# Two score units ahead of the last query tile, with that tile's norm worked out inside the first attention group

**Profile.** How to read it: one execution, slowest core, us unless ns; L and a number is a source line. 1 busy time by engine, 2 the same in 40 slices (tenths; PEclk the granted TensorE clock), 3 DMA queues, 4 the chain that set the end, 5 groups by cost and what they waited for, 6 DMA issues and landing times.

```text
span 609.8 us, 10483 instructions
## 1 busy us (share of the span) xinstructions
PE 589.3 (97%) x3022; PEld 286.5 (47%) x3024; DVE 447.9 (73%) x1072; ACT 402.6 (66%) x1116; POOL 276.9 (45%) x218
## 2 busy tenths in 40 slices
PE   9999999999999999998899999979999999999996
PEld 6455444444444444443345445434544444446542
DVE  5898976566667787877799999969998455647532
ACT  5888335555554777778999999969998244444100
POOL 0490014244420355555988878858887000002442
PEclk9999999999999999999999999989999999999999
DMA  8921103344411289895999999999999667441211
GB/s 302 405 94 69 70 1 134 126 172 172 172 40 64 42 204 215 180 229 99 188 177 183 188 181 190 196 193 184 180 192 178 180 241 271 169 180 70 87 54 70
DMA packets 181086, 96.70 MB, mean 159 GB/s; under 512 B 170544, under 2 KB 171696, under 8 KB 177200
## 3 DMA queue, kind: packets, MB, share of 16 engines
q1 hardware_dynamic: 179504, 91.95, 62.1%
q0 software_dynamic: 960, 3.15, 1.5%
q10 hardware_dynamic: 576, 1.05, 0.5%
HBM read 52.08 MB, written 2.10 MB: 89 GB/s over the span
## 4 chain that ended last, share of the span: by engine, by line
PE 78%; DVE 9%; ACT 6%; issue 3%; DMA 2%; POOL 1%; SPq 0%; DVEq 0%
PE bank L1358 72%; ACT arena L786 3%; DMA arena<-arena 2%; PE bank L1590 2%; ACT arena L781 2%; PE bank L1389 1%; DVE arena L1208 1%; PE bank L1705 1%; DVE ln_st L863 1%; PE bank L1376 1%; DVE arena L1012 1%; DVE arena L869 1%; DVE arena L876 1%; POOL arena L500 1%; PE bank L1368 1%
## 5 line engine op out<-in xcount | busy, mean ns | idle before, releaser
L1358 PE MATMUL bank<-arena 128*128 128x512 f16 (+1 forms) x2436 | 540.4, 380 | 11.8 <-DMA arena<-arena 5.2
L1358 PEld LDWEIGHTS bank<-arena 128*128 128x128 f16 (+1 forms) x2436 | 236.3, 98 | 293.5 <-issue 14.9
L500 POOL TENSOR_TENSOR arena<-arena 128x512 f16<-128x512 f32 x128 | 149.8, 1171 | 35.0 <-ACT arena L781 29.8
L1208 DVE CUSTOM_DVE_ANT_0 arena<-bank,arena 128x512 f32<-128x512 f32 x128 | 87.9, 687 | 14.9 <-PE bank L1358 10.1
L786 ACT ACTIVATE arena<-arena,lift 128x512 f32<-128x512 f32 x128 | 91.5, 715 | 5.2 <-DVE lift L1211 3.3
L859 DVE SCALAR_TENSOR_TENSOR arena<-arena 128x512 f16<-128x512 f32 (+1 forms) x104 | 72.8, 750 | 29.6 <-ACT arena L545 28.8
L781 ACT ACTIVATE arena<-arena 128x512 f16<-128x512 f32 x128 | 78.8, 616 | 2.3 <-DMA arena<-arena 2.3
L545 ACT ACTIVATE arena<-arena 128x512 f16<-128x512 f32 (+1 forms) x100 | 55.8, 616 | 35.3 <-DMA arena<-in_stream 18.5
L490 POOL TENSOR_TENSOR arena<-arena 128x512 f16<-128x512 f32 x32 | 45.1, 1408 | 65.0 <-DVE arena L1127 65.0
L565 ACT ACTIVATE bank<-bank 128x128 f32<-128x128 f32 x192 | 50.5, 263 | 19.5 <-PE bank L1358 16.7
L513 POOL TENSOR_TENSOR arena<-arena 128x512 f16<-128x512 f32 x4 | 4.6, 1160 | 92.6 <-ACT arena L827 87.8
(11 more groups left out here) (155 smaller groups left out, 484.0 us busy)
## 6 DMA issues: line engine op xcount, KB each, us to landing
arena<-in_stream SPq DMA_DIRECT2D x28, 1024.0 KB, 5.0
arena<-in_ffn_scale SPq DMA_DIRECT2D x11, 768.0 KB, 4.7
arena<-in_ffn_int SPq DMA_DIRECT2D x11, 512.0 KB, 3.3
arena<-arena SPq DMA_TRANSPOSE x160, 3.4
arena<-in_nat SPq DMA_DIRECT2D x2, 1024.0 KB, 9.2
arena<-in_stream ACTq DMA_DIRECT2D x4, 256.0 KB, 5.8
arena<-in_x SPq DMA_DIRECT2D x1, 1024.0 KB, 7.7
x_rows<-arena SPq DMA_DIRECT2D x4, 256.0 KB, 2.0
```

The lines of the kernel that those rows point to most:

```text
L500: nc.gpsimd.tensor_tensor(p_nat[u][:, S2:2 * S2], xn[:, (u + 2) % 4, :], p_nat[u][:, 0:S2], ALU.subtract).then_inc(p_lo, 1)
L1208: nc.vector.tensor_tensor_reduce(xn[:, (u + 2) % 4, :], bank[u % 4][:], mask[:, u % 2, :], -1.0, BIG, ALU.add, ALU.min, nmax[:, u % 4, 0:1 ...
L1358: mm = nc.tensor.matmul(out_ap, w, m, start=start and n == 0, stop=stop and n == 3 * len(pairs) - 1, skip_group_check=True)
```

**Timings so far.**

| | before |
|---|---|
| time, median of 3 runs | 611.29 us (610.24 to 611.3) |
| the profiled execution: its time / its span | 611.56 us / 609.8 us |
| TensorE busy (matmul) | 589.3 us, 97% |
| VectorE / ScalarE / GpSimd busy | 447.9 / 402.6 / 276.9 us |
| mean granted clock of TensorE | 0.995 |
| chain of waits: share of TensorE | 78% |

**Computes.**

```python
x = x + L0_xattn(layernorm(x), ctx)            # fake-quantised matmul
x = x + L0_ffn(layernorm(x), int4 weights)     # SwiGLU, hidden 1376
# the part that the change touches: 32 query heads, 8 key/value heads, head size 128
h = layernorm(x)                               # 512 tokens (2 x 256), 512 wide
q = rmsnorm(h @ q_proj_w.T, q_norm_w)          # per head
k = rmsnorm(ctx @ k_proj_w.T, k_norm_w)        # 512 context rows per batch entry
v = ctx @ v_proj_w.T
p = softmax(q @ k.T / sqrt(128) + mask)
x = x + (p @ v) @ o_proj_w.T
x = x + L1_ffn(layernorm(x))                   # top-1 of 8 experts
```

**Modification.** TensorE issues scores 0 and 1 of group 0 before the last query tile's projection instead of after it. VectorE and ScalarE leave that tile out of the query loop and deal with it inside group 0: ScalarE takes its squares after exponential 0; VectorE takes the reciprocal root by a shifted-integer start and three Newton steps (12 small instructions in all) after maximum 3, and the norm and high part after maximum 4; GpSimd takes its low part after that of unit 5; its transpose is issued after that of unit 6. It has a buffer of its own (`late_unit`, `late_nat`). The table of the exponential is loaded after the root of tile 2. The four pieces of the first output weight, cut beside the tiles of the last group, are spread 1, 1, 2 instead of 2, 1, 1, 0. TensorE's loop over the middle query groups is one turn shorter, and the last two groups are written out.

```diff
--- before.py
+++ after.py
@@ -133,6 +133,7 @@
         q_nat = [at(112 + 2 * s, 2 * D, F16) for s in range(4)]
         wq_hi = [at(188 + 8 * s, ITEM, F16) for s in range(2)]
         wq_lo = [at(192 + 8 * s, ITEM, F16) for s in range(2)]
+        late_unit, late_nat = at(20, D, F32), at(16, 2 * D, F16)
         p_nat = [at(kib, 2 * S2, F16) for kib in (96, 98, 100, 102, 112, 114, 116, 118)]
         pT = [at(kib, 2 * KT * 512, F16).rearrange("p (x n) -> p x n", x=2 * KT) for kib in (88, 188, 196, 16)]
 
@@ -185,6 +186,7 @@
         psum_p = sb("psum_p", [P, 8], F32)
         inv_p = sb("inv_p", [P, 8], F32)
         inv_row = sb("inv_row", [P, 512], F32)
+        newton = sb("newton", [P, REP], F32)
         top = sb("top", [P, T], F32)
         first = sb("first", [P, T], F32)
 
@@ -380,13 +382,13 @@
 
             sp.wait_ge(w2_scaled, HT - 1)
             sp.dma_start(mask, mask_in.rearrange("(q p) n -> p q n", p=P)).then_inc(mask_loaded, 16)
-            def turn_q(kv, t):
+            def turn_q(kv, t, source=None):
                 m = 4 * kv + t
                 sp.wait_ge(q_cut_lo, m + 1)
                 base = (2 * kv + t // QT) * (2 * REP * S)
                 heads = q_all[:, bass.ds(base, 2 * REP * S)].rearrange("p (x n) -> p x n", x=2 * REP)
-                sp.dma_start_transpose(heads[:, :, (t % QT) * P:(t % QT + 1) * P], q_nat[t]).then_inc(
-                    q_landed[t], 16)
+                sp.dma_start_transpose(heads[:, :, (t % QT) * P:(t % QT + 1) * P],
+                                       q_nat[t] if source is None else source).then_inc(q_landed[t], 16)
 
             def q_group(kv, par):
                 if not (isinstance(kv, int) and kv == KV - 1):
@@ -400,7 +402,8 @@
                 q_group(2 * m, 0)
                 q_group(2 * m + 1, 1)
             q_group(6, 0)
-            q_group(7, 1)
+            for t in range(T - 1):
+                turn_q(KV - 1, t)
 
 
             def turn_p(g, par, u):
@@ -416,7 +419,11 @@
                     sp.wait_ge(scored, 64)
                     sp.dma_start(late, stream[WO + 1]).then_inc(ring_in[1], 16)
                 for u in range(8):
+                    if g == 1 and u == 4:
+                        sp.wait_ge(q_landed[T - 1], 16 * KV)
                     turn_p(g, g % 2, u)
+                    if g == 0 and u == 6:
+                        turn_q(KV - 1, T - 1, late_nat)
 
             sp.wait_ge(pv_done, 2 * G - 3)
             load_item(WO + 2, 0)
@@ -484,15 +491,16 @@
             scale_w2(HT - 1, 0)
 
 
-            def q_lo_part(kv, t):
+            def q_lo_part(kv, t, unit, nat):
                 m = 4 * kv + t
                 pool.wait_ge(q_cut_hi, m + 1)
-                nc.gpsimd.tensor_tensor(q_nat[t][:, D:2 * D], xn[:, t % 2, :], q_nat[t][:, 0:D],
-                                        ALU.subtract).then_inc(q_cut_lo, 1)
-
-            with pool.Fori(0, KV) as kv:
+                nc.gpsimd.tensor_tensor(nat[:, D:2 * D], unit, nat[:, 0:D], ALU.subtract).then_inc(q_cut_lo, 1)
+
+            with pool.Fori(0, KV - 1) as kv:
                 for t in range(T):
-                    q_lo_part(kv, t)
+                    q_lo_part(kv, t, xn[:, t % 2, :], q_nat[t])
+            for t in range(T - 1):
+                q_lo_part(KV - 1, t, xn[:, t % 2, :], q_nat[t])
 
 
             def p_lo_part(k, u):
@@ -502,6 +510,8 @@
 
             for k in range(8 * G):
                 p_lo_part(k, k % 8)
+                if k == 5:
+                    q_lo_part(KV - 1, T - 1, late_unit, late_nat)
 
 
             for t in range(T):
@@ -557,7 +567,7 @@
                                          bank[TURN_BANKS[stage][t]][:].rearrange("p (c n) -> p c n", c=C),
                                          ACT.Copy).then_inc(xT_cut_hi, 1)
 
-            def norm_square(n, par, square, source, bias=eps, scale=1.0 / HD):
+            def norm_square(n, par, square, source, bias=eps, scale=1.0 / HD, root=True):
 
                 act.wait_ge(n_proj, n + 1)
                 wait(act, n_inv, n - 1)
@@ -565,6 +575,8 @@
                     nc.scalar.activation(square[:, h * HD:(h + 1) * HD], source[:, h * HD:(h + 1) * HD],
                                          ACT.Square, scale=1.0 / W_SCALE,
                                          accum_out=sumsq[:, par, h:h + 1]).then_inc(n_square, 1)
+                if not root:
+                    return
                 act.wait_ge(n_square, REP * (n + 1))
                 nc.scalar.activation(rms[:, par, :], sumsq[:, par, :], ACT.Sqrt, bias=bias[:],
                                      scale=scale).then_inc(n_rms, 1)
@@ -731,8 +743,9 @@
                     q_cut(j - 8, j - 8)
 
 
-            def q_square_of(kv, t):
-                norm_square(16 + 4 * kv + t, t % 2, bank[2 + t % 2], bank[Q_BANKS[t]], eps_q, Q_SCALE / HD)
+            def q_square_of(kv, t, root=True):
+                norm_square(16 + 4 * kv + t, t % 2, bank[2 + t % 2] if root else bank[7], bank[Q_BANKS[t]], eps_q,
+                            Q_SCALE / HD, root)
 
             def o_cut(kv, par, pieces=range(C)):
                 wait(act, o_group, kv - 1)
@@ -740,9 +753,10 @@
                 cut(WO + kv if first else 2 * kv + 13, par if first else 1, chunks(wo_hi[par]), W_SCALE, pieces)
 
             def q_group(kv, par):
-                for t in range(T):
-                    if isinstance(kv, int) and kv + 1 >= KV:
-                        o_cut(0, 0, Q_PIECES[t])
+                last = isinstance(kv, int) and kv == KV - 1
+                for t in range(T - 1 if last else T):
+                    if last:
+                        o_cut(0, 0, [[0], [1], [2, 3]][t])
                     elif not (isinstance(kv, int) and kv == 0):
                         q_cut(kv + 1, 1 - par, Q_PIECES[t])
                     if not (isinstance(kv, int) and kv == 0 and t < 2):
@@ -762,6 +776,7 @@
             q_group(6, 0)
             q_group(7, 1)
 
+
             nc.scalar.activation(table[:, 1:2], eps[:], ACT.Exp)
 
 
@@ -777,7 +792,7 @@
                     if u < 4:
                         act.wait_ge(cut_lo, C * WO)
                     else:
-                        act.wait_ge(q_landed[u - 4], 16 * KV)
+                        act.wait_ge(q_landed[u - 4], 16 * KV if u < 7 else 16 * (KV - 1))
                 nc.scalar.activation(p_nat[u][:, 0:S2], xn[:, (u + 2) % 4, :], ACT.Copy).then_inc(p_hi, 1)
 
             def attend(g, u):
@@ -800,6 +815,8 @@
             for g in range(G):
                 for u in range(8):
                     attend(g, u)
+                    if g == 0 and u == 0:
+                        q_square_of(KV - 1, T - 1, root=False)
                     if 11 <= g < 11 + C and u == 3:
                         late_hi_piece(g - 11)
             p_hi_part(G - 1, 7)
@@ -1173,6 +1191,30 @@
             q_group(7, 1)
 
 
+            square, root = rms[:, 1, :], inv_rms[:, 1, :]
+
+            def late_first():
+
+                dve.wait_ge(n_square, REP * (16 + T * KV))
+                then(nc.vector.tensor_scalar(square, sumsq[:, 1, :], Q_SCALE / HD, EPS * Q_SCALE, ALU.mult, ALU.add))
+                then(nc.vector.tensor_scalar(root.bitcast(I32), square.bitcast(I32), 1, None, ALU.logical_shift_right))
+                then(nc.vector.tensor_scalar(root.bitcast(I32), root.bitcast(I32), -1.0, 1597463007.0, ALU.mult,
+                                             ALU.add))
+
+            def late_step():
+
+                then(nc.vector.scalar_tensor_tensor(newton[:], root, -0.5, root, ALU.mult, ALU.mult))
+                then(nc.vector.tensor_tensor(newton[:], newton[:], square, ALU.mult))
+                then(nc.vector.scalar_tensor_tensor(root, newton[:], 1.5, root, ALU.add, ALU.mult))
+
+            def late_norm():
+                nc.vector.scalar_tensor_tensor(
+                    late_unit.rearrange("p (h n) -> p h n", h=REP),
+                    bank[Q_BANKS[T - 1]][:].rearrange("p (h n) -> p h n", h=REP),
+                    1.0 / W_SCALE, root.unsqueeze(2).broadcast_to([P, REP, HD]), ALU.mult, ALU.mult).then_inc(n_unit, 1)
+                dve.wait_ge(n_unit, 16 + T * KV)
+                nc.vector.tensor_scalar(late_nat[:, 0:D], late_unit, 1.0, None, ALU.mult).then_inc(q_cut_hi, 1)
+
             def spread_copy(g, pair):
                 dve.wait_ge(spread, 2 * g + pair + 1)
                 wait(dve, o_scaled, 2 * g + pair)
@@ -1203,8 +1245,8 @@
                 wait(dve, p_lo, k - 3)
                 if first and u == 0:
                     dve.wait_ge(mask_loaded, 16)
-                if first and u in (2, 3):
-                    dve.wait_ge(q_cut_lo, T * KV - 3 + u)
+                if first and u == 2:
+                    dve.wait_ge(q_cut_lo, T * KV - 1)
                 nc.vector.tensor_tensor_reduce(xn[:, (u + 2) % 4, :], bank[u % 4][:], mask[:, u % 2, :], -1.0, BIG,
                                                ALU.add, ALU.min, nmax[:, u % 4, 0:1]).then_inc(masked, 1)
```

(37 more changed lines are left out.)

**Outcome.** Slower: a run takes 0.65% more time than it did.

| | before | after |
|---|---|---|
| median | 610.98 us (610.24 to 612.98, 6 runs) | 614.79 us (614.53 to 615.63, 6 runs) |
| ratio | | 1.0065, 95% interval 1.0048 to 1.0082 |
| profiled execution: time / span | 611.56 / 609.8 us | 614.55 / 612.8 us |
| VectorE busy | 447.9 us | 452.3 us |

The changed kernel is slower by 3.8 us, about five times the forecast. VectorE is busy 4.4 us longer, and no other engine is.

The account below looks back on a forecast made before the run. ScalarE's chain of waits, ending in unit 15's transpose, was taken to set the end. Minus 1.0, plus 1.0, plus 1.0 to 1.4, less GpSimd's recovery, gave about 0.8 us later: 612.1 us, range 609.9 to 613.5.

Parts of the forecast that it names:

- Slower, and by which road: From query projections into attention: unit 15's transpose about 0.8 us later; chance of slower 0.35, of faster 0.18.
- the lead would be gone by maximum 5: VectorE in group 0: maximum 5 near 290.05 us, against 290.03 before, so nothing is left of the lead.
- GpSimd's low part would set maximum 10 back: GpSimd, back to back at 1.22 us a unit, takes in the tile's low part; maximum 10 slips about 1.0 us.
- a change of under 0.2%: Kernel time: the outcome within 0.2% of the time before, given a chance of 0.47.
- twelve small VectorE steps at 0.21 us, 2.5 us in all: VectorE in group 0: the last tile's root steps, each sized by the distance from reciprocal to norm, paid back from the lead.
- The lead at exponential 0, 2.2 us: ScalarE: exponential 0 need not follow the last tile's root and norm, so it comes about 2.2 us sooner.
- The squares behind it: ScalarE between exponentials 0 and 1: four squares cost 1.22 us, so exponential 1 comes about 1.0 us sooner.
- Norm and copy, 1.1 us: VectorE in group 0: the last tile's norm and copy pay back about 1.1 us of the lead.
- Low part and transpose, 1.0 to 1.4 us: GpSimd and a full DMA queue: the last tile's low part and 1.37 us transpose, overlapping, delay unit 15 that much.
- The steps' plain length: VectorE in group 0: twelve steps at 0.21 us each, 2.5 us, counted as paid back from the lead.
- time won back after it: Up to unit 15: what GpSimd wins back is subtracted from the delay, with no size of its own.

**Why the prediction was wrong in size.**

The main cause of the measured slowdown (614.79 us against 610.98, ratio 1.0065) is the work of the last query tile that the change puts inside attention's first group. ScalarE and the DMA queue had no gap there before, and VectorE's twelve small steps took twice as long there as they do when nothing holds them. With all of that work left out, and only the two scores ahead and the early table load kept, the kernel took 608.77 us, ratio 0.9966. So without this work the early scores are worth 2 us, and the work inside the group cost 6 (1.0065 against 0.9966).

Below, maximum k is that of attention unit k, and units 8 and up belong to the second group.

- **Slower, and by which road: right.** The prediction said that the lead would be gone by maximum 5 and that GpSimd's low part would set maximum 10 back. So it came: VectorE's maximum 5 and then GpSimd's extra low part are on the chain of waits. It gave a change of under 0.2% the greater chance, though.
- **The step that failed: twelve small VectorE steps at 0.21 us, 2.5 us in all.** They took 4.95 us (286.36 to 291.31). Three took 1.09, 1.01 and 1.00 us instead of 0.16, because both inputs lay in SBUF and a tensor-tensor instruction of GpSimd was under way. With the estimate held in PSUM, every Newton step took 0.16 to 0.17 us beside the same GpSimd work, all twelve took 2.32 us, the gap between maxima 3 and 4 fell from 5.78 to 3.15 us, and the kernel took 612.53 us, ratio 1.0042. The Trainium skill, page "SBUF — State Buffer", section "Who interferes with whom", states that a VectorE instruction with two SBUF inputs contends with a GpSimd instruction that reads SBUF, that this contention is an exclusive lock, and that the order of issue decides who blocks. The trace agrees, with a four-element step that ends when the 1.2 us instruction of GpSimd does.
- **Why it could be seen ahead.** A like hold is in the profile of the kernel before: two cuts of a weight piece in a row (all operands in SBUF) took 2.25 us, with a GpSimd instruction that began 0.16 us after the first. A single cut that began ahead of GpSimd's instruction took 0.69.

```profile
274.03 2.25 DVE L859 SCALAR_TENSOR_TENSOR arena<-arena 128x512 f16<-128x512 f32 x2
...
274.19 1.54 POOL L490 TENSOR_TENSOR arena<-arena 128x512 f16<-128x512 f32 x1 [1.44 <-DVE arena L1127]
...
277.46 0.69 DVE L859 SCALAR_TENSOR_TENSOR arena<-arena 128x512 f16<-128x512 f32 x1
```

- **The lead at exponential 0, 2.2 us: mis-sized as well.** Exponential 0 came 1.27 us sooner (284.03 against 285.30). The squares behind it took the 1.2 us that the prediction gave them, so exponential 1 came 0.2 us sooner and not 1.0. The change puts two cuts in a row ahead of tile 2's norm. They took 2.24 us with GpSimd busy from 279.69 to 281.22, and the reciprocal came at 281.69, though the root had ended at 280.81. Two cuts at 0.69 us would have ended 0.9 us sooner (an estimate), which is what the lead lacks. That this is the same hold is read from the traces and was not tried by itself.
- **Norm and copy, 1.1 us: right in the changed kernel, for the wrong reason.** The copy took 0.43 us there, since GpSimd was idle behind the long steps. With the nine steps left out it ran beside GpSimd and took 1.04 us.
- **Low part and transpose, 1.0 to 1.4 us: about right in size.** Without them the kernel took 612.78 us, ratio 1.0039, 1.6 us less, and maximum 10 came 1.0 us sooner. By the ratios they weigh more where the nine steps are out as well: 1.0046 without the steps, 0.9992 without steps, low part and transpose. That is 3.3 us, and the traces show 1.8 up to the middle of attention. The excess is not explained; the intervals of the two ratios leave about 1.9 to 4.7 us, and the second trace is of the longest of its ten runs.
- **The steps' plain length, counted as a cost: it is none.** Without the nine Newton steps the kernel took 613.76 us, ratio 1.0046, the same as with unheld steps. Maximum 4 then waits for GpSimd's low part of unit 0 and starts 5.50 us after maximum 0. With unheld steps it starts at 5.60, and maximum 5 at 7.98 us in both.
- **What was not foreseen and cost little.** TensorE idled 5.75 us before group 1, and its clock was 0.68 and 0.64 in the ten microseconds from 290 us. With the clock kept at 1.00 by idle matmuls, the kernel was no faster (ratio 1.0086, interval 1.0057 to 1.0116). In the changed kernel TensorE waits for transposes at 305.06 and 306.32 us anyway.

Up to maximum 10 the parts add up. It came 4.1 us late: 2.1 for the holds, 1.0 for low part and transpose, 2.3 for squares, three integer steps, norm and copy, less the lead of 1.3. Each of the first three is the difference of two kernels, counted from maximum 0. The prediction had it about 1.0 us late there, and took off something for time won back after it, without a size; the delay was still 3.5 us some 100 us later. In the kernel's time they add up only roughly: taking out the holds saves 1.4 us, the steps with their holds 1.2, low part and transpose 1.6, and steps, low part and transpose together 4.5, each with an uncertainty of 1.3 us or more.

**What to carry to other kernels.**

Before placing VectorE work beside GpSimd, look where its inputs lie and what GpSimd is doing at that moment: a step of four elements can cost the rest of a GpSimd instruction (1.00 to 1.09 us instead of 0.16 here). A chain of tiny dependent steps paid that once for each of the three GpSimd instructions that it met; one PSUM input in each step avoided it. And price moved work on every queue that it enters, not by the lead that it opens at the head. Here the early scores alone were worth 2 us, and the moved work cost 6 in a stretch where ScalarE and the DMA queue had no gaps.

**What the runs showed of the hardware.**

- A VectorE instruction with both inputs in SBUF ended with the GpSimd instruction beside it: 1.00 to 1.09 us for [128 x 4], against 0.16 with GpSimd idle, and 0.16 to 0.17 beside GpSimd with one input in PSUM. Between two GpSimd instructions one step got through, so that three of nine were held.
- The copy from float32 to float16 in SBUF, 128 x 512, with one input, was held too: 0.43 us alone, 0.93 and 1.04 us beside GpSimd. Maxima, which have one input in PSUM, kept 0.66 to 0.69 us throughout. The same section of the Trainium skill's page "SBUF — State Buffer" counts copies, casts and `tensor_scalar` instructions, where they run in a two-port mode, among what can contend with GpSimd; the two long copies, which are `tensor_scalar` instructions, agree.
- GpSimd was held in turn: its 128 x 512 difference took 1.16 us alone and 1.53 to 1.54 us where it started behind one of the cuts (279.69 in the changed kernel, 0.16 us after the cuts' start).
- TensorE at a clock of 0.68 and 0.64 in two windows of 5 us cost at most 0.4 us here, as it was not what the passage waited for. Counted from maximum 0, a point 42 us on came 0.4 us sooner with the clock kept at 1.00, and a point 116 us on no sooner.
